# Attention and routed experts on one core: spare tiles with rows of their own, all weight remainders on VectorE, loads and stores reordered, q's weights split in pieces

## The edit

- Each of the 8 spare tiles gets 128 extra rows of `out` of its own (the output grows from 128 to 1024 extra rows); padding rows name the last 128. A spare tile is no longer marked as new, so that it does not wait for the adds before it.
- The zeros for the extra rows and for the spare tiles are stored in 3 DMAs in place of 9, and later: behind the loads of v and of the residual rows of block 0, which also change places.
- GpSimd no longer computes the remainders of the last two experts' weights. VectorE computes four of them ahead of the second stage (two before) and two behind its first four splits (two before).
- The loads of the weights of experts 6 and 7 wait until the dispatch of the last block but one has landed.
- In the last block VectorE finds the places of that dispatch ahead of the weights' transposition, four operations earlier.
- At the start q's weights are cast and subtracted in four column pieces, the first ahead of the input's splits and three behind them.
- TensorE's own order of work is unchanged.

```diff
     expert=np.arange(NE)[None, :],
     first_row=CAP * np.arange(NE)[None, :],
     own_token=ROW % 2 == np.arange(2)[None, :],
-    spare_row=TOK + ROW,
+    spare_row=TOK + P * np.arange(SPARE_TILES)[None, :] + ROW,
     row=ROUTED_ROW,
     before=ROW < COL,
 )
...
     tile_start=P * np.arange(TOK // P)[None, :],
     upto=np.tril(np.ones((NE, NE))).reshape(1, -1),
     tile=np.arange(E_TILES)[None, :],
-    spare_row=TOK + ROW,
+    spare_row=TOK + (SPARE_TILES - 1) * P + ROW,
 )
 
 
...
         self.raw_o = lent("raw_o", [P, C, E])
         self.x2 = sb("x2", [P, NU, 2, E])
 
-        self.spare0 = lent("spare0", [P, XW])
+        self.spare0 = lent("spare0", [P, E + SPARE_TILES * (XW - E)])
         self.xn2 = sb("xn2", [P, TPB, XW])
         self.xT2 = sb("xT2", [P, 2, TPB, P])
 
...
 
         def store_spares():
             sp.wait_ge(spare0_set, 2)
-            sp.dma_start(out[TOK:TOK + P, :], mem.spare0[:, 0:E]).then_inc(spare0_out, 16)
-            for i in range(SPARE_TILES):
-                sp.dma_start(xs[NE * CAP + i * P:NE * CAP + (i + 1) * P, :], mem.spare0[:, :]).then_inc(spare0_out, 16)
+            zeros = mem.spare0[:, 0:E].unsqueeze(1).broadcast_to([P, SPARE_TILES, E])
+            spare_xs = xs[NE * CAP:NE * CAP + SPARE_TILES * P, :].rearrange("(i p) w -> p i w", p=P)
+            sp.dma_start(out[TOK:TOK + SPARE_TILES * P, :].rearrange("(i p) e -> p i e", p=P), zeros).then_inc(spare0_out, 16)
+            sp.dma_start(spare_xs[:, :, 0:E], zeros).then_inc(spare0_out, 16)
+            sp.dma_start(
+                spare_xs[:, :, E:XW], mem.spare0[:, E:E + SPARE_TILES * (XW - E)].rearrange("p (i w) -> p i w", i=SPARE_TILES)
+            ).then_inc(spare0_out, 16)
 
         def iteration(b):
             p, attends = b + 1, 0 <= b < NB
...
                 sp.dma_start(mem.late[:, :], late).then_inc(late_in, 16)
                 store_x1(b, 0)
                 sp.wait_ge(pv_ready, NB * NU)
+                sp.wait_ge(listed, 16 * TPB * TOPK * (NB - 1))
                 for e in range(6, NE):
                     load_expert(e)
             if not projects:
...
             if b == -1:
                 sp.wait_ge(k_zero, 1)
             load(p, 1)
-            if b == -1:
-                store_spares()
             if attends:
                 store_x1(b, 0)
             if b == NB - 2:
                 load_expert(0)
             for o in range(8, OUTS):
                 store(p, o)
+            if attends:
+                sp.wait_ge(v4_done, (b + 1) * NU)
+            load(p, 2)
             if b == -1:
                 sp.wait_ge(wo_hi_done, 1)
                 sp.wait_ge(wo_lo_done, 1)
                 load_x2(0)
-            if attends:
-                sp.wait_ge(v4_done, (b + 1) * NU)
-            load(p, 2)
+                store_spares()
             if b == NB - 2:
                 load_expert(1)
 
...
             act.wait_ge(w_in[w], 16)
             nc.scalar.copy(w_split[:, 0, w], w_raw[w]).then_inc(w_hi_done, 1)
 
+        def upper_piece(o):
+            part = slice(o * P, (o + 1) * P)
+            act.wait_ge(w_in[0], 16)
+            nc.scalar.copy(w_split[:, 0, 0, :, part], w_raw[0][:, :, part]).then_inc(w_hi_done, 1)
+
         root1(0)
-        upper_weight(0)
+        upper_piece(0)
         for c in range(C):
             split_chunk(0, c)
+        for o in range(1, C):
+            upper_piece(o)
         for w in range(1, 3):
             upper_weight(w)
         act.wait_ge(bias_in, 16)
...
                 put(b, 1)
             if routes:
                 dispatch(b - 1)
-            if known(b) and b == NB:
-                for e in range(NE - POOLS, NE):
-                    pool.wait_ge(we_hi, e + 1)
-                    pool.tensor_tensor(
-                        mem.w_lo[:, e], mem.w_raw[:, e], mem.w_hi[:, e].bitcast(F32), ALU.subtract).then_inc(we_lo_pool, 1)
 
         pool.memset(kdi[:, :, :, :], 0.0).then_inc(k_zero, 1)
-        pool.wait_ge(w_lo_done, 2)
+        pool.wait_ge(w_lo_done, C + 1)
         pool.memset(diag[:, :, :, :], 0.0).then_inc(diag_zero, 1)
         pool.wait_ge(diag_zero, 1)
         blocks(pool, iteration)
...
             chain.wait()
 
             chain.step(dve.tensor_scalar(first[:, :], start[:, :], 0.0, None, ALU.is_equal))
-            chain.step(dve.tensor_scalar(behind[:, :], e_of[:, :], float(NE), None, ALU.is_ge))
-            chain.wait()
-            chain.step(dve.tensor_tensor(first[:, :], first[:, :], behind[:, :], ALU.max))
+            chain.wait()
+            chain.step(dve.scalar_tensor_tensor(
+                first[:, :], e_of[:, :], float(NE), first[:, :], ALU.is_lt, ALU.mult))
             chain.wait()
             chain.step(dve.tensor_copy(mem.tile_new[:, :], first[:, :]))
             chain.step(dve.tensor_scalar(start[:, :], start[:, :], float(P), None, ALU.mult))
...
             sums(b, 1)
             choose(r)
             lower_a(b, 0)
+            find_places(r)
             transpose_weights(b, 1)
             on = slice((NC - 2) * W, (NC - 1) * W)
             dve.wait_ge(wtsT_done, NB * NU)
             dve.tensor_copy(diag[on, :, NC - 2, :], wtsT[on]).then_inc(diag_dve, 1)
             transpose_v(b, 1)
-            find_places(r)
             add_bias(b, 0)
             add_bias(b, 1)
             lower_a(b, 1)
...
             dve.tensor_copy(mem.pad_row[:, :], base[:, :]).then_inc(pads_ready, 1)
             make_tables()
             dve.wait_ge(tb, T_STEPS)
-            for e in range(2, NE - POOLS - 2):
+            for e in range(2, LOWERED):
                 lower_expert(e)
 
         def lower_weight(w):
-            dve.wait_ge(w_hi_done, w + 1)
+            dve.wait_ge(w_hi_done, C + w)
             dve.tensor_tensor(
                 w_split[:, 1, w], w_raw[w], w_split[:, 0, w].bitcast(F32), ALU.subtract).then_inc(w_lo_done, 1)
+
+        def lower_piece(o):
+            part = slice(o * P, (o + 1) * P)
+            dve.wait_ge(w_hi_done, o + 1)
+            dve.tensor_tensor(
+                w_split[:, 1, 0, :, part], w_raw[0][:, :, part], w_split[:, 0, 0, :, part].bitcast(F32),
+                ALU.subtract).then_inc(w_lo_done, 1)
 
         dve.memset(mem.eps[:, :], LN_EPS)
         dve.memset(wgp[:, :, :], 0.0).then_inc(wg_zero, 1)
         statistics1(0)
         apply1(0)
-        lower_weight(0)
+        lower_piece(0)
         for c in range(C):
             split_chunk(0, c)
+        for o in range(1, C):
+            lower_piece(o)
         for w in range(1, 3):
             lower_weight(w)
         dve.memset(mem.spare0[:, :], 0.0).then_inc(spare0_set, 1)
...
         dve.wait_ge(const_in, 16)
         dve.wait_ge(spare0_set, 1)
         dve.tensor_copy(
-            mem.spare0[:, X_ROW:X_ROW + 1].bitcast(U32), CONSTS.of(cst, "spare_row")).then_inc(spare0_set, 1)
+            mem.spare0[:, E:E + SPARE_TILES * (XW - E)].rearrange("p (i w) -> p i w", i=SPARE_TILES)[:, :, 0].bitcast(U32),
+            CONSTS.of(cst, "spare_row")).then_inc(spare0_set, 1)
         dve.tensor_copy(mem.before[:, :], CONSTS.of(cst, "before"))
         dve.tensor_copy(base[:, :], CONSTS.of(cst, "first_row")).then_inc(consts_set, 1)
         dve.wait_ge(wo_hi_done, 1)
...
             for o in range(first, last):
                 w, f = o // C, (o % C) * P
                 if known(p) and p == 0:
-                    if o % C == 0:
-                        pe.wait_ge(w_lo_done, w + 1)
+                    if o < C:
+                        pe.wait_ge(w_lo_done, o + 1)
+                    elif o % C == 0:
+                        pe.wait_ge(w_lo_done, C + w)
                 if not (known(p) and p == 0 and o < 2):
                     pe.wait_ge(out_done, p * OUTS + o - 1)
                 n = 0
...
 
         for r in range(U):
             split(0, r)
-        for e in range(4, NE - mixed["POOLS"]):
+        for e in range(mixed["LOWERED"], NE):
             lower_weight(e)
-        for e in range(mixed["POOLS"]):
-            dve.wait_ge(mixed["we_lo_pool"], e + 1)
-            dve.sem_inc(mixed["we_lo"], 1)
         tiles(dve, tile)
 
     @block.tensor
...
```

More of the change, by code:

```diff
@@ L202, in __init__ @@
             self.first = sb("first", TABLE, F32, late)
-            self.behind = sb("behind", TABLE, F32, late)
         self.vst = sb("v", [P, H, PER])
@@ L247, in mixing_stage @@
     A_STEPS = 3
-    T_STEPS = 20
-    POOLS = 2
+    LOWERED = 6
+    T_STEPS = 19
     w_split, xT, xin, outs, kdi, diag = mem.w_split, mem.xT, mem.xin, mem.outs, mem.kdi, mem.diag
@@ L353, in mixing_stage @@
     we_lo = sem("we_lo")
-    we_lo_pool = sem("we_lo_pool")
     diag_dve = sem("diag_dve")
@@ L837, in apply2 @@
             if known(r) and r == 0:
-                dve.wait_ge(spare0_out, 16 * (1 + SPARE_TILES))
+                dve.wait_ge(spare0_out, 16 * 3)
                 dve.memset(xn2[:, :, X_EXPERT + TOPK:XW], 0.0).then_inc(xn2_set, 1)
@@ L916, in make_tables @@
```

(6 more changed lines are left out.)

## The program it belongs to

```python
def reference(x, Wq, bq, Wk, bk, Wv, bv, Wo, bo, Wg, We):     # x: (4, 2048, 512), float32
    # attention, H = 16 heads of D = 32
    y = _layernorm(x)
    Q, K, V = (einsum('nse,fe->nsf', y, W) + b for W, b in ((Wq, bq), (Wk, bk), (Wv, bv)))
    Q, K, V = (t.reshape(n, s, h, d).transpose(0, 2, 1, 3) for t in (Q, K, V))
    ...
    # experts: Wg (512, 8), We (8, 512, 512), the best K = 2 of 8 for each token
    logits = jnp.einsum('btd,de->bte', x, Wg)
    gate = jax.nn.softmax(logits, axis=-1)
    top_val, top_idx = jax.lax.top_k(gate, K)
    top_w = top_val / (jnp.sum(top_val, axis=-1, keepdims=True) + 1e-09)
    x_experts = jnp.einsum('btd,edm->btem', x, We)
    out = jnp.sum(jnp.take_along_axis(x_experts, top_idx[..., None], axis=2) * top_w[..., None], axis=2)
    ...
    x = x + attention(_layernorm(x))
    x = x + experts(_layernorm(x))
```

## Baseline

| | before |
|---|---|
| median of 3 runs | 1466.16 us (1465.96 to 1468.17) |
| the profiled execution's own time | 1465.03 us |
| its span in the profile | 1463.0 us |
| granted TensorE clock, mean | 0.975 of full speed |
| PE busy | 1379.3 us, 94% |
| PE weight loads busy | 1120.7 us, 77% |
| DVE busy | 887.4 us, 61% |
| ACT busy | 555.5 us, 38% |
| POOL busy | 485.5 us, 33% |
| mean DMA rate | 188 GB/s |

### Its profile

The page is one execution under the profiler, slowest core; times in us unless marked ns, Lnnn a source line. Parts: engine busy times, 40 slices in busy tenths (PEclk is TensorE's granted clock), DMA queues, the critical chain, the costliest instruction groups (busy, mean ns, idle before and its releaser), DMA issues.

```text
span 1463.0 us, 31420 instructions
## 1 busy us (share of the span) xinstructions
PE 1379.3 (94%) x10480; PEld 1120.7 (77%) x10481; DVE 887.4 (61%) x2189; ACT 555.5 (38%) x964; POOL 485.5 (33%) x336
## 2 busy tenths in 40 slices
PE   6989999999999999999999999653999999999996
PEld 5878888888888888888888888533878888888884
DVE  4357676676585675765766755659455555555552
ACT  4345455364363554553644544442111111111110
POOL 2012232222322312223233223226264544444443
PEclk9999999999999999999999999775999999999998
DMA  6956766757667667667576666756598887888885
GB/s 228 252 159 181 224 183 202 218 164 231 202 175 228 197 198 216 168 211 214 170 237 202 183 188 193 239 201 208 121 193 183 165 161 159 172 162 163 165 149 69
DMA packets 206459, 275.62 MB, mean 188 GB/s; under 512 B 14992, under 2 KB 113680, under 8 KB 203792
## 3 DMA queue, kind: packets, MB, share of 16 engines
q1 hardware_dynamic: 176672, 204.68, 48.8%
q0 software_dynamic: 29680, 69.48, 21.9%
HBM read 133.00 MB, written 141.10 MB: 187 GB/s over the span
## 4 chain that ended last, share of the span: by engine, by line
PE 88%; DMA 4%; issue 3%; DVE 2%; POOL 1%; ACT 1%; SPq 1%; POOLq 0%; DVEq 0%; ACTq 0%
PE p_pr L1135 34%; PE p_ex_fo L1451 25%; PE p_gp L1184 10%; PE p_sc L1151 4%; PE p_ex_tp L1434 4%; PE p_pv L1169 4%; PE p_gp L1197 2%; PE p_gp L1119 2%; PE p_sc L1212 1%; POOL xs_scratch L705 1%; DMA s_v<-v_scratch 1%; DMA out<-s_ex_y,s_row_of 1%; DMA xs_scratch<-s_xn,s_slot 1%; DMA v_scratch<-s_outs 0%; SPq L494 0%
## 5 line engine op out<-in xcount | busy, mean ns | idle before, releaser
L1135 PE MATMUL p_pr<-s_xT,s_w_split 128*128 128x512 f32 x2304 | 553.3, 395 | 0.0
L1135 PEld LDWEIGHTS p_pr<-s_xT,s_w_split 128*128 128x128 f32 x2304 | 426.9, 188 | 96.3 <-issue 8.9
L1451 PE MATMUL p_ex_fo<-s_w_hi,s_ex_xT 128*128 x1080 | 371.3, 405 | 1.6 <-DVE s_ex_xT L1397 1.6
L1372 POOL DMA_INDIRECT out<-s_ex_y,s_row_of x135 | 210.5, 1560 | 234.8 <-issue 120.3
L1451 PEld LDWEIGHTS p_ex_fo<-s_w_hi,s_ex_xT 128*128 128x128 f32 x1080 | 203.6, 189 | 43.6 <-issue 2.2
L680 POOL TENSOR_TENSOR s_wts<-s_wts,s_total 128x1024 f32<-128x1024 f32 x32 | 75.6, 2363 | 433.8 <-DVE s_total L779 433.8
L1385 ACT CAST s_ex_xT<-p_ex_tp 128x512 fp32r<-128x512 f32 x135 | 79.2, 587 | 366.6 <-PE p_ex_tp L1434 366.6
L1451 PE MATMUL p_ex_fo<-s_w_lo,s_ex_xT 128*128 x540 | 211.6, 392 | 0.0
L1413 DVE TENSOR_SCALAR s_ex_y<-p_ex_fo,s_weight 128x512 f32<-128x512 f32 x135 | 101.3, 751 | 160.8 <-PE p_ex_fo L1451 134.8
L705 POOL DMA_INDIRECT xs_scratch<-s_xn,s_slot x128 | 128.3, 1002 | 212.2 <-DVE s_slot L911 171.7
L1184 PE MATMUL p_gp<-s_wo,s_a_split 128*128 128x512 f32 x768 | 181.5, 392 | 3.8 <-DVE s_x L810 3.1
(11 more groups left out here) (136 smaller groups left out, 1418.7 us busy)
## 6 DMA issues: line engine op xcount, KB each, us to landing
s_ex_x<-xs_scratch SPq DMA_DIRECT2D x135, 260.0 KB, 3.0
s_xin<-x SPq DMA_DIRECT2D x16, 1024.0 KB, 5.8
q_scratch<-s_outs SPq DMA_DIRECT2D x64, 256.0 KB, 5.3
s_q<-q_scratch SPq DMA_DIRECT2D x64, 256.0 KB, 4.3
k_scratch<-s_outs SPq DMA_DIRECT2D x64, 256.0 KB, 4.2
s_kdi<-k_scratch SPq DMA_DIRECT2D x64, 256.0 KB
v_scratch<-s_outs SPq DMA_DIRECT2D x64, 256.0 KB, 3.3
s_x<-x SPq DMA_DIRECT2D x64, 256.0 KB
```

The lines of the kernel that those rows point to most:

```text
L1135: mm = pe.matmul(pr[:, o % 2, :], w_split[:, sp_, w, c, f:f + P], xT[:, mp, c, :], start=(n == 0), stop=(n == 3 * C - 1))
L1372: pool.indirect_dma_start(out, bass.IndirectOffsetOnAxis(row_of[:, r:r + 1].bitcast(U32), 0), yout[:, r % U, :], None, compute_op=ALU.add) ...
L1451: mm = pe.matmul(fo[:, r % U, :], xT[:, r % U, s_, c, :], w.rearrange("p e m -> p (e m)"), start=(k == 0), stop=(k == 3 * C - 1))
```

## On the chip

Run time went down by 0.78%.

| | before | after |
|---|---|---|
| median | 1467.16 us (4 runs, 1465.96 to 1469.88) | 1456.30 us (4 runs, 1454.38 to 1457.30) |
| ratio, 95% interval | | 0.9922 [0.9903, 0.9941] |
| profiled execution, its span | 1465.03, 1463.0 us | 1456.91, 1455.1 us |
| granted TensorE clock, mean | 0.975 | 0.976 |

The kernel became faster, by 10.9 us in the medians and by 7.9 us between the two traces. The forecast was 22 us, to 1444 us, and the time lies outside its range of 1438 to 1450. The profiled execution of the kernel before took 1465.03 us, less than any of its four timed runs (1465.96 us or more), so the traces show less of a gain than the medians do.

The account below looks back on a forecast made before the run. TensorE was taken to bound the kernel almost everywhere, its order staying and only its idle stretches shrinking. The terms 11.5 + 5 + 3 + 1.8 + 1 = 22.3 us gave 1444 us, with a range of 1438 to 1450.

Parts of the forecast that it names:

- The main cause of the gain: At the end, spare tiles' adds no longer wait for one another, the last about 1 us behind VectorE's last scaling: 11.5 us off.
- block 0 term: TensorE's 4.06 us wait for the first block's v ends, but larger spare stores precede block 1's q: 1 us kept.
- The slower outcome that I named: Larger spare stores delay block 1's q and k by some 25 us of transfers, adds still trail: about 1472 us; slower 0.02.
- The held-back loads: Between the stages, holding back experts 6 and 7's loads lets the last-but-one dispatch land at about 972: 5 us off.
- The subtractions taken from GpSimd: Between the stages, VectorE's tiny operation of 3.11 us takes a fraction of a microsecond without GpSimd's subtractions: 3 us off.
- The start: At the start, casting and subtracting q's weights in pieces lets the projections start 1.8 us sooner.

## Afterwards

### Why the prediction was right in its way and wrong in its size

The kernel became 10.9 us faster in the medians. Two things carry the gain: the last adds of the spare tiles no longer wait for one another (6.2 us between the two traces), and the last-but-one dispatch no longer lands behind two weight loads (4.8 us). Larger stores in block 0 took 5.1 us of it back. Ratios below are to the kernel before, timed beside each kernel; that of the changed kernel is 0.9922, and a difference of two ratios is uncertain by about 3.7 us.

**The main cause of the gain is right, its size was read from the wrong row.** Spare tiles no longer wait for each other's adds, and that is the largest piece of the gain. I priced it at 11.5 us, as the time from the add at 1445.23 to the one at 1456.71 us of the kernel before, and took VectorE's scaling at 1443.3 us for the last. It was the last but two. The chain of waits had left TensorE at that point; two more tiles were still being computed, and their scalings start 2.72 us apart, the last at 1448.76 us. That work stands in front of the last add whether or not the adds wait. The traces give 6.2 us (8.18 us from the last scaling to the last add before, 1.97 after), and with the waits alone put back the kernel took 1463.11 us, a ratio of 0.9958 against the changed kernel's 0.9922, 5.3 us; its last add came 7.91 us behind its last scaling, 5.9 us more than without them. The step that failed is this term of the sum, 11.5 us for 6.2: missed by 5.3 us.

**The sign of the block 0 term was wrong.** I saw that the stores of zeros would stand in front of the stores of block 1's q and that TensorE's results can only be copied out when their buffers are free, and still booked a gain of 1 us, since TensorE's wait of 4.06 us for v would go. It went, and a wait of 8.03 us came. Together with a lower clock (granted 0.89 in place of 0.96 between 52 and 100 us; a mixture of the levels 1.2 and 2.4 GHz) block 0 cost 5.1 us more than before: the 24 products behind the wait took 8.42 us, 24 such products ahead of it 5.73. In the traces of three further kernels whose block 0 is the same, it cost 3.2, 4.1 and 5.2 us more than before. The cause is the bytes: the spare stores grew from 2.4 to 4.2 MB. Without the 2 MB of zeros for the output's extra rows the stall fell from 8.0 to 2.1 us and the kernel took 1450.79 us (ratio 0.9877), 6.6 us less. In that trace block 0 took 1.9 us less than before, so moving the stores was a gain, a little above the 1 us I booked, and it was their growth, 7.0 us, that turned the sign. What was moved within the queue matters little: with the small pieces alone moved early the stall was 6.5 us, with the 2 MB moved early 8.1 us, and 7.0 to 8.2 us in the four traces with all stores as changed. Missed by 6.1 us, the largest miss: I had the sum of the bytes in hand (1.8 MB more, which is 5 us at the 350 to 400 GB/s that the trace shows while these stores run) and did not use it as a delay of q. The slower outcome that I named, 1472 us, asked for this hold-up of q together with adds that still trail one another; the first came, the second did not.

This bears on the order of one queue. The Trainium skill ("DMA: Bandwidth & Descriptors", Queues, rings and completion order) says that on each DMA engine descriptors are consumed in ring order and that SyncE owns one row of rings. By that rule a transfer waits for the bytes issued ahead of it on the same row. The traces agree: with the small pieces moved early q's stores were issued 4.5 us sooner (69.66 in place of 74.18 us) but took a median of 11.9 in place of 8.3 us to land, and with 2 MB less ahead of them they were issued 5.6 us sooner and took 8.2 us.

**The held-back loads were priced rightly.** Predicted 5 us, with a landing some 3 us behind the last issue; it landed 3.8 us behind it, VectorE's wait for the dispatch fell from 7.02 to 1.87 us, and the last `apply2` (the scaling of the second layer norm, which must wait for the dispatch) gained 4.8 us on the instructions ahead of it. With the two loads issued early again the wait was 6.11 us and the kernel took 1459.89 us, a ratio of 0.9941, 2.8 us more, which is not clear of the uncertainty: that the loads delayed the dispatch rests on the wait in the traces, and what it is worth in the whole time is not shown more closely.

**The subtractions taken from GpSimd gave next to nothing.** I booked 3 us, because a two-element operation of VectorE took 3.11 us beside them. The operation did become short, 0.22 us, and VectorE's four subtractions did fit into the wait for the first tile. But TensorE transposes four tiles before its first product, and the fourth tile's transposes started 4.2 us behind the first tile's, for want of its rows: in the kernel before the first product came 0.41 us behind those transposes, and that was all there was to win in that trace. With the subtractions back on GpSimd the kernel took 1457.62 us (ratio 0.9918), no slower; there the rows came earlier, TensorE waited 1.71 us, and the first product came 0.7 us later behind the last `apply2` than in the changed kernel. The step that failed: a long operation on the chain of waits was taken for the only thing that held its successor.

The Trainium skill ("SBUF — State Buffer", SBUF: two separate sides) says that VectorE and GpSimd share one pair of ports, as an exclusive lock held for a whole instruction, and that a VectorE instruction with two inputs in SBUF contends for it with a GpSimd instruction that reads SBUF. The traces agree: the operation took 0.22 us without GpSimd's subtraction, and beside it it ended with it, at 1013.23 us where the subtraction ended at 1013.21 (3.11 us), and with the subtractions put back at 1010.87 where it ended at 1010.85 (3.76 us). Its length is what was left of the other's.

**The start was nearly right.** Predicted 1.8 us; the projections start 1.6 us sooner, and 0.8 us are lost again because ScalarE's later casts delay the copying out of a result. Some of that comes back on the way, and at the first scores of block 0 1.25 us are left. This is read from the two traces; no run put the pieces alone back together.

**The sum.** Forecast 11.5 + 5 + 3 + 1.8 + 1 = 22.3 us. Between the traces it is 6.2 + 4.8 + 0.2 + 1.25 - 5.1, and 0.55 us of small steps, which makes 7.9 us. The medians differ by 10.9 us (0.59% to 0.97% at 95%, or 8.7 to 14.2 us), 3 us more than this pair of traces accounts for. Of these, 2.7 us lie in which executions were profiled: that of the kernel before took 1465.03 us, 2.1 less than its median, and that of the changed kernel 1456.91 us, 0.6 more than its own. Why runs of one kernel differ so (those of the kernel before by 3.9 us) is left open.

### What to carry to other kernels

A serial tail is worth the time from the last instruction of the work that remains to the last of the tail, not the length of the chain's last steps: look up the last instruction of each engine before taking the difference. Stores that nobody waits for can still delay the loads and stores behind them on the same queue, here by their bytes; before moving or enlarging such a store, divide its bytes by the rate in the trace and compare with the slack of the next transfer that somebody needs. And when an operation on the chain of waits is shortened, look for the next condition of its successor: here the transposes of a tile that had landed late, done only 0.4 us ahead of the operation's result.

### What the runs showed of the hardware

- The time that SyncE takes to issue a DMA followed the backlog here, and not the DMA: the same 1 MB load of x was issued in 0.34 us at 15.73 us and in 5.00 us at 69.13 us, and the same 32 KB in 1024 pieces in 0.49 us early, in 3.58 us behind 2 MB of zeros and in 8.39 us behind 4 MB.
- With the spare stores in the queue the core moved about 350 to 400 GB/s, where the mean of the kernel is 191 GB/s; 2 MB less in the queue brought block 1's q stores out at 68.58 in place of 74.18 us, 5.6 us sooner.
- A VectorE operation on 128x2 elements took 0.22 us alone and 3.11 and 3.76 us beside GpSimd's 128x2048 subtraction, and ended within 0.02 us of it in both traces.
- The same stores gave stalls from 7.0 to 8.2 us in four traces, so a difference of 1 us between two single traces of block 0 says nothing.
